# Second attention's values in 32 columns a strip, spread to the heads on GpSimd

**Trace summary.** One profiled execution on the slowest core, in us unless ns is written; L12 is line 12 of the kernel. 1 busy time (PEld: TensorE's weight loads), 2 busy tenths in 40 slices (PEclk: granted clock), 3 DMA queues, 4 the chain that ended last, 5 costly groups with the idle time before them and its releaser, 6 DMA issues. The chain is left out here.

```text
span 1048.9 us, 40199 instructions
## 1 busy us (share of the span) xinstructions
PE 967.2 (92%) x13576; PEld 788.5 (75%) x13578; DVE 843.0 (80%) x2514; ACT 581.5 (55%) x1481; POOL 623.4 (59%) x1028
## 2 busy tenths in 40 slices
PE   4999999999899997499999998999999999999993
PEld 4677777777577775289989986788888888788872
DVE  0688999999999997565555566789999999999974
ACT  1555555565455554145555553556666666666663
POOL 2243434334278888467655545578887777677746
PEclk9999999999999999699999998999999999999997
DMA  4322211343334320145445552111111111111101
GB/s 84 83 55 55 48 46 44 92 98 86 76 101 115 107 69 29 55 137 162 145 129 146 145 142 79 39 36 44 48 42 36 39 36 38 37 38 37 33 19 32
DMA packets 106391, 75.55 MB, mean 72 GB/s; under 512 B 21360, under 2 KB 97776, under 8 KB 106224
## 3 DMA queue, kind: packets, MB, share of 16 engines
q1 hardware_dynamic: 98032, 56.55, 20.8%
q0 software_dynamic: 8192, 16.79, 5.7%
HBM read 39.75 MB, written 33.55 MB: 70 GB/s over the span
## 5 line engine op out<-in xcount | busy, mean ns | idle before, releaser
L726 ACT ACTIVATE arena<-PS 128x512 f32<-128x512 f32 (+4 forms) x736 | 271.6, 388 | 367.0 <-PE PS L1354 264.8
L1354 PE MATMUL PS<-arena 128*32 128x128 f32 (+5 forms) x9104 | 443.1, 289 | 31.2 <-DMA logit_bias<-in_bias 12.7
L1354 PEld LDWEIGHTS PS<-arena 128*32 128x32 f32 (+3 forms) x9104 | 366.1, 149 | 70.0 <-DVE arena L1316 19.7
L642 POOL DMA_INDIRECT moe_in<-moe_results,slot x128 | 129.6, 1013 | 117.4 <-PE PS L1354 33.1
L1354 PE MATMUL PS<-w,arena 128*128 x960 | 187.3, 313 | 2.9 <-DVE arena L1222 1.4
L550 POOL DMA_INDIRECT moe_rows<-moe_in,slot x128 | 125.8, 983 | 57.8 <-issue 33.4
L1354 PEld LDWEIGHTS PS<-w,arena 128*128 128x128 f32 x960 | 132.9, 192 | 17.8 <-issue 6.2
L570 POOL TENSOR_TENSOR arena<-arena,minus_half 128x2 f32<-128x2 f32 (+1 forms) x69 | 47.3, 686 | 164.9 <-DVE arena L913 161.4
L1229 DVE TENSOR_TENSOR arena<-PS,b_rows 128x256 f32<-128x256 f32 x160 | 67.9, 424 | 77.3 <-PE PS L1354 72.9
L1354 PE MATMUL PS<-wv_wo,arena 128*32 128x128 f32 (+1 forms) x1280 | 105.8, 346 | 0.0
L1241 DVE TENSOR_REDUCE arena<-PS 128x8 f32<-128x616 f32 x128 | 96.3, 794 | 11.4 <-PE PS L1354 10.9
(11 more groups left out here) (153 smaller groups left out, 1624.4 us busy)
## 6 DMA issues: line engine op xcount, KB each, us to landing
moe_rows<-zeros SPq DMA_DIRECT2D x64, 160.0 KB, 2.5
arena<-moe_rows SPq DMA_DIRECT2D x40, 256.0 KB
moe_results<-arena SPq DMA_DIRECT2D x40, 256.0 KB, 2.4
residual<-in_x SPq DMA_DIRECT2D x64, 64.0 KB
w<-in_W SPq DMA_DIRECT2D x32, 128.0 KB
arena<-in_ctxC SPq DMA_DIRECT2D x64, 64.0 KB, 2.1
out<-arena SPq DMA_DIRECT2D x64, 64.0 KB, 2.1
arena<-in_ctxA SPq DMA_DIRECT2D x32, 112.0 KB, 2.1
```

The source lines that it names most:

```text
L642: g.indirect_dma_start(out=gathered(b, k), out_offset=None, in_=ys_flat[b // CB][:, :], in_offset=bass.IndirectOffsetOnAxis(ap=POS[k][:, b ...
L726: A.activation(o, i, ACT.Copy).then_inc(s[done], 1)
L1354: return T.matmul(o, l, r, start=start, stop=stop)
```

**Starting point.**

| | before |
|---|---|
| median of 3 runs | 1051.17 us (1048.81 to 1051.26) |
| profiled execution, its own time | 1050.62 us |
| profiled execution, span | 1048.9 us |
| TensorE (PE) busy | 967.2 us (92%) |
| VectorE (DVE) busy | 843.0 us (80%) |
| ScalarE (ACT) busy | 581.5 us (55%) |
| GpSimd (POOL) busy | 623.4 us (59%) |

**Reference program.**

```python
def _L1_xattn_ref(query, key, value, Wq, bq, Wk, bk, Wv, bv, Wo, bo):
    Q = query @ Wq + bq
    K = key @ Wk + bk
    V = value @ Wv + bv
    ...
    scores = jnp.einsum('bhqd,bhkd->bhqk', Q, K) / jnp.sqrt(jnp.float32(D_K))
    attn = jax.nn.softmax(scores, axis=-1)
    out = jnp.einsum('bhqk,bhkd->bhqd', attn, V)
    out = out.transpose(0, 2, 1, 3).reshape(b, sq, D_MODEL)
    return out @ Wo + bo
...
x = x + jnp.tanh(g_xattn[1]) * _L1_xattn_ref(_layernorm(x), ctx_1024, ctx_1024, ...)
x = x + jnp.tanh(g_ffn[1]) * _L1_ffn_ref(_layernorm(x), ...)   # rounded to fp8 before its product
```

**Patch.** Before, each of the 12 products for the values had a 128-column right side, `wvm`, which holds Wv with every column of other heads set to zero. Now each has the 32 columns of Wv that belong to its head number in each of the four groups, and ScalarE copies 96 columns in place of 384. GpSimd then multiplies the compact values, each run of 8 repeated for 4 heads, with a 0/1 mask (`vmask`), and writes the 384 columns that the later product reads. TensorE waits for that product of GpSimd (`V1_made`) before `num`. The mask is set up with 12 strided memsets in place of four copies.

```diff
-        wvm = cc(GH * D)
+        vmask = cc(NKB * P)
+        VC1 = [cc(NKB * KEYS) for _ in range(2)]
...
@@ GpSimd, constants
-            for made in (one_hot, sum1, wvm, mx1):
+            for made in (one_hot, sum1, vmask, mx1):
                 g.memset(made, 0.0).then_inc(s["c_consts"], 1)
...
-                g.tensor_copy(wvm.rearrange("q (h g e) -> q h g e", h=GH, g=NG)[:, q, :, q * DH1:(q + 1) * DH1],
-                              wv1[:, :].rearrange("q (g e) -> q g e", g=NG)[:, :, q * DH1:(q + 1) * DH1]).then_inc(s["c_consts"], 1)
+                for c in range(NKB):
+                    h = (GH * c + q) // NKB
+                    g.memset(vmask[strip, :].rearrange("q (c g h e) -> q c g h e", c=NKB, g=NG, h=GH)[:, c, :, h, :],
+                             1.0).then_inc(s["c_consts"], 1)
...
@@ GpSimd, step_c, between the last rounding operation and the step's last gather
+                if (b := t.at(6)) is not None:
+                    p = t.par(6)
+                    pool.wait_ge(s["V1_cp"], b + 1)
+                    wait_free(pool, s["num_mm"], b - 1)
+                    g.tensor_tensor(V1[p].rearrange("q (s h e) -> q s h e", h=GH, e=DH1),
+                                    VC1[p].rearrange("q (s o e) -> q s o e", o=1, e=DH1).to_broadcast([P, NKB * NG, GH, DH1]),
+                                    vmask.rearrange("q (s h e) -> q s h e", h=GH, e=DH1), ALU.mult).then_inc(s["V1_made"], 1)
...
@@ ScalarE, step_c
-                    wait_edge(act, t, s["num_mm"], b - 1)
-                    cp(V1[t.par(6)], PS[:, 2, 0:TAIL], "V1_cp")
+                    wait_free(act, s["V1_made"], b - 1)
+                    cp(VC1[t.par(6)], PS[:, 2, 0:NKB * KEYS], "V1_cp")
...
@@ TensorE, step_c
-                            last = mm(PS[strips[q], 2, c * P:(c + 1) * P], ctxc[t.ring(6, 4)][:, at:at + KEYS],
-                                      wvm[:, h * D:(h + 1) * D])
+                            last = mm(PS[strips[q], 2, c * KEYS:(c + 1) * KEYS].rearrange("q (g e) -> q g e", g=NG),
+                                      ctxc[t.ring(6, 4)][:, at:at + KEYS],
+                                      wv1[:, :].rearrange("q (g h e) -> q g h e", g=NG, h=GH)[:, :, h, :])
...
-                    wait_edge(pe, t, s["V1_cp"], b + 1)
+                    pe.wait_ge(s["V1_made"], b + 1)
```

More of the change, by code:

```diff
@@ L306, in flamingo_two_layers @@
             gy_made0 gy_made1 ctxc_loaded c_consts u_made x2_made x2b_made stats3 agg3 varc_made rsc_made nb_made xn3_made xT3_mm xT3_cp
-            QT_mm QT_cp KT_mm KB_made S1_mm mx1_made mxT_mm mxT_cp ST_mm exp1 V1_mm V1_cp den_mm rd1_made num_mm OT1_made
+            QT_mm QT_cp KT_mm KB_made S1_mm mx1_made mxT_mm mxT_cp ST_mm exp1 V1_mm V1_cp V1_made den_mm rd1_made num_mm OT1_made
             Y1_mm x3_made stats4 agg4 xb4_made z4_made
@@ L619, in _ @@
                 strip = slice(KEYS * q, KEYS * q + KEYS)
-                pool.wait_ge(s["c_consts"], 4 + 5 * q)
+                pool.wait_ge(s["c_consts"], 4 + 7 * q)
                 g.affine_select(out=one_hot[strip, :].rearrange("q (h k) -> q h k", h=GH),
@@ L623, in _ @@
                                 base=0, pattern=[[-1, GH], [0, KW]], channel_multiplier=1).then_inc(s["c_consts"], 1)
-                pool.wait_ge(s["c_consts"], 4 + 5 * q + 1)
+                pool.wait_ge(s["c_consts"], 4 + 7 * q + 1)
                 for c in range(NKB):
@@ L629, in _ @@
                         s["c_consts"], 1)
-                pool.wait_ge(s["c_consts"], 4 + 5 * q + 4)
-                g.tensor_copy(wvm.rearrange("q (h g e) -> q h g e", h=GH, g=NG)[:, q, :, q * DH1:(q + 1) * DH1],
-                              wv1[:, :].rearrange("q (g e) -> q g e", g=NG)[:, :, q * DH1:(q + 1) * DH1]).then_inc(s["c_consts"], 1)
-            pool.wait_ge(s["c_consts"], 4 + 5 * GH)
+                for c in range(NKB):
+                    h = (GH * c + q) // NKB
+                    g.memset(vmask[strip, :].rearrange("q (c g h e) -> q c g h e", c=NKB, g=NG, h=GH)[:, c, :, h, :],
+                             1.0).then_inc(s["c_consts"], 1)
+            pool.wait_ge(s["c_consts"], 4 + 7 * GH)
             def gather(b, k):
@@ L1520, in _ @@
             pe.wait_ge(s["y_made"], NCH * NT)
-            pe.wait_ge(s["c_consts"], 4 + 5 * GH)
+            pe.wait_ge(s["c_consts"], 4 + 7 * GH)
             pe.wait_ge(s["kq_step"], SETUP_STEPS)
```

**Estimate beforehand.** The prediction took GpSimd as the last stage's pace with two gathers a step and VectorE with one. It summed 1051 + 12 + 2 - 2 = 1063 us, range 1052 to 1075.

**After the run.** The edit cost 0.72% of the run time.

The changed kernel took 1058.07 us (median of 10, 1054.65 to 1060.5) where the kernel before took 1050.81 us (median of 10, 1048.21 to 1051.77): a ratio of 1.0072, 95% interval 1.0056 to 1.0087. It is slower by about 7 us.

The account below looks back on a forecast made before the run.

Parts of the forecast that it names:

- The term for the two-gather steps: Last stage, steps 12 to 25: the added GpSimd multiply, estimated at 0.85 us, all lengthens the loop, 14 x 0.85 = +12 us.
- The rival of the prediction: Two-gather steps stay near 6.0 us, earlier denominator takes 0.1 us from 60 steps: 1045 us; faster by over 0.3%: 0.09.
- Neither TensorE nor ScalarE sets the pace: Last stage: shorter products and eviction give at most 0.1 us a step over some 36 steps, -2 us as likely part.
- -2 us for the products: Last stage: gain from fewer product columns on TensorE and ScalarE's smaller eviction, over some 36 steps.
- +2 us for late roots: One-gather steps: GpSimd's loop becomes about 5.73 us, as long as VectorE's step; +2 us over 36 steps.
- VectorE as the pace: Last stage with one gather a step, from step 26: VectorE, busy 97.82 of 100 us, sets the step.

**Why the prediction came true in sign and size, and where it was off.**

The changed kernel took 1058.07 us against 1050.81 us; forecast were 1063 us (1052 to 1075) and slower with a chance of 0.80. A step is one turn of the last stage's loop; the rounding chain is GpSimd's three operations that round the last feed-forward's input to fp8.

- **Main cause, shown.** The change puts a multiply of 1.00 us a step on GpSimd. In steps 12 to 25 of the last stage GpSimd, with two gathers and the rounding chain, was already the pace by a little: 6.0 us a step, with no wait but 0.17 and 0.27 us ahead of its gathers. With 0.27 us less work for GpSimd these steps of the kernel before fell by 0.09 us only, so another path stood at 5.9 us. With the multiply the step becomes 7.05 us. With the multiply left out in these 14 steps alone the kernel took 1043.7 us, 0.5% under the kernel before on the same chip (1048.5 us), where the changed kernel was 0.7% above it (1058.1 against 1050.8 us): the whole loss is there. In these steps TensorE waits for GpSimd's last rounding operation, 1.62 us where it was 0.25 us, and never for the multiply's product. The multiply alone, without the shorter products, made the kernel 1.4% slower (1064.3 us).
- **The term for the two-gather steps (forecast 14 x 0.85 = +12 us) held, a little small.** The trace has +14.4 us. The multiply took 1.00 to 1.04 us, not 0.85 us; the estimate took the time of a 128x512 one (1055 ns) in proportion, and the smaller one was hardly shorter. Three of the 14 steps also met a lower TensorE clock in the profiled execution (below), while some of the first ones were shorter than 7.05 us. The rival of the prediction, that the multiply would fill waits beside the gathers, hardly happened: ahead of the second gather 0.15 us stand in place of 0.27 us, ahead of the first 0.17 us as before.
- **"Neither TensorE nor ScalarE sets the pace" failed.** The forecast gave the shorter products -2 us. Alone (no multiply) they made the kernel 1.1% faster, 1037.4 against 1048.5 us. In the steps from 7 to 12 and from 62 on the pace was a loop through both engines: denominators on TensorE, their reciprocal and `OT1` (numerators times reciprocals) on VectorE, scores and all later products on TensorE again. Its mark in the trace of before is small: VectorE's reciprocal waits 0.32 us for TensorE in each early step, and TensorE 0.28 us for `OT1`. The products for the values lie on that loop. It fell from 5.77 to 5.40 us a step. The changed kernel keeps this at both ends, 1.8 and 2.7 us. The sum lacked this -4.5 us. It outweighs the +2.4 us by which the term above was too small; without that second miss the forecast would have been further off, so part of its closeness is luck.
- **In the steps with one gather the sum was right (forecast 0, measured -0.6 us), the reason was not; this is luck.** The forecast had -2 us for the products against +2 us for late roots, with VectorE as the pace since it was busy 97.8%. With one of GpSimd's additions cut short the kernel before kept its 5.79 us a step, and VectorE then waited 0.31 us for TensorE in every second step: the loop was the pace, and VectorE had hardly more room. With the loop shortened and no multiply the step fell from 5.81 to 5.64 us, and VectorE had no wait left. So the products were worth 4.7 us over these 36 steps, or some 6 us (36 x 0.17 us, an estimate) without the one long step at a lower clock that this run had. The multiply takes it back: 5.80 us, with both VectorE (59.98 of 60 us) and GpSimd (root to root 5.79 us, one wait of 0.16 us) full.
- **What VectorE's busy time holds.** In these traces several of its operations on SBUF data last until GpSimd's operation beside them has ended: one on two columns with two inputs took 0.15 us before and 0.44 us beside the multiply, and ended within 0.02 us of it. One on 128 columns with two inputs took 0.34 us beside an idle GpSimd and 0.62 us beside an addition. One on 128 columns with a single input took 0.22 us before and 1.02 us beside the multiply in the two-gather steps. The Trainium skill, SBUF — State Buffer, section "SBUF: two separate sides", says that VectorE and GpSimd share one pair of ports as an exclusive lock. By it a VectorE operation takes the lock in a 2-port mode, or with two SBUF inputs against a GpSimd operation that reads SBUF; whichever engine starts first has it for the whole instruction, and the other is fully blocked. The trace agrees in these rows: the multiply had started first, at 821.69 against 822.26 us. VectorE's operations with one input from PSUM and one from SBUF kept their 0.34 us. Cutting the GpSimd addition short released 0.1 us a step and brought the kernel without the multiply from 1037.4 to 1033.2 us; the rest passed to GpSimd's next operation.

**What stays open.** In the steps with one gather of the changed kernel both engines are full, and operations of both are longer than elsewhere. With about 0.3 us less of GpSimd work a step went from 5.80 to 5.73 us only, so neither its time on GpSimd nor the held operations alone explain the 5.80 us. How the 0.16 us to 5.64 us divides between them was not settled. That the loop through TensorE and VectorE was the pace there before the change is argued from the two runs above; in the trace of the kernel before, VectorE itself shows no wait from 800 to 890 us. The multiply alone added nothing there to the longer loop of before: the step stayed at 5.81 us.

The Trainium skill, GPSIMD Engine Reference, section "Elementwise — side-by-side cycle accounting", gives 4497 ns for a two-input addition of 2048 columns in fp32. In proportion that makes an estimate of 0.84 us for 384 columns; the trace has 1.00 us, and the measurement decides.

**What to carry to other kernels.**

Work moved to an idle-looking engine is priced in the steps where that engine is fullest, not by its mean share: GpSimd was busy 59% over the span, and 14 of 64 steps made the loss. Ask of each phase of a pipelined loop which turn is the longest, by the distance between two starts of the same operation and the waits in it; two engines that wait 0.3 us for each other once a step can be a loop: here 0.46 us taken from one of them gave back 0.38 us a step or more. A busy share near 100% does not show that an engine is the pace when its operations can stand while they count as busy.

**What the runs showed of the hardware that was not expected.**

In the profiled execution of the changed kernel the granted TensorE clock fell three times in the steps with two gathers, while it was 1.00 in all these windows before the change and with the multiply left out. Windows of the changed kernel (length; busy time of PE, PEld, DVE, ACT, POOL with their instructions; granted clock, DMA):

```profile
700.00:705.00 5.00, 3.62 (x66) 2.90 (x58) 3.77 (x12) 1.93 (x8) 4.58 (x7) 0.86 0.10 26
705.00:710.00 5.00, 4.70 (x109) 3.92 (x102) 3.83 (x14) 3.63 (x10) 4.10 (x9) 0.80 0.15 43
...
715.00:720.00 5.00, 3.49 (x47) 2.79 (x49) 4.47 (x12) 1.07 (x4) 4.58 (x8) 0.73 0.16 43
...
775.00:780.00 5.00, 5.00 (x125) 4.36 (x117) 4.04 (x9) 2.93 (x9) 4.64 (x8) 0.66 0.10 25
```

Means of 0.66 to 0.86 are stretches in part at 2.4 and in part at 1.2 GHz. TensorE's timeline there:

```profile
702.55 0.23 PE L1553 MATMUL PS<-identb,arena 128*128 128x128 bf16 x1 [1.17 <-POOL arena L686]
702.95 3.37 PE L1363 MATMUL PS<-arena 32*128 32x308 f32 x56 [0.17 <-issue]
...
717.00 0.23 PE L1553 MATMUL PS<-identb,arena 128*128 128x128 bf16 x1 [1.47 <-POOL arena L686]
717.15 3.79 PE L1363 MATMUL PS<-arena 32*128 32x308 f32 x56
```

Each time TensorE had just stood for GpSimd, 1.17, 1.47 and 1.58 us, and the scores' products then took 3.37, 3.79 and 2.91 us in place of 2.14 us. But waits of 1.46 to 1.62 us in the steps between brought no fall. The kernel with the multiply alone kept its clock at 1.00 in all these windows and lost 12.7 us in this stretch all the same, so the lower clock is an addition and not the cause. It comes to at most 3.7 us in this execution, the sum of what the three groups of products took above 2.14 us.

The 12 products for the values showed the limit of making them narrow: with a quarter of the columns the group of 36 products that they belong to takes 1.71 us in place of 2.17 us, 0.46 us less, where a cost in proportion to columns would have taken 0.54 us off (an estimate: three quarters of a third of 2.17 us).
